# Eight transformer stages on eight cores: another order of the same steps on every engine, other PSUM banks, other filler matmuls

### What is the reference?

```python
# one attention stage; A3 multiplies the scores by an input and masks per head
q, k, v = split(x @ Wq + bq), split(kv @ Wk + bk), split(kv @ Wv + bv)
scores = einsum('bhqd,bhkd->bhqk', q, k) / sqrt(16)
scores = scores * attention_weights                 # A3 only
scores = where(mask, -inf, scores)                  # all but A4
out = merge(einsum('bhqk,bhkd->bhqd', softmax(scores), v)) @ Wo + bo
x = layernorm(x + out) * gamma + beta               # A5: layernorm of the sum goes on, the sum stays
...
x = x + gelu(x_norm @ w1 + b1) @ w2 + b2            # F1; F0 has relu, then a layernorm
```

### Which lines change?

Only the strings change. The orders of TensorE, VectorE, ScalarE and GpSimd hold the same steps as before; the order of the two stores stays. On TensorE, K of A4 goes from steps 138 and 143 (of 246) to steps 98 and 107, V of A4 from 141 and 153 to 141 and 178. On VectorE the two `k_eo` steps of A4 (two instructions each) go from places 123 and 124, right ahead of batch 0's sum that ends A3, to places 87 and 94, in A2's end. The `v` steps of A4 go from 140 and 142 to 126 and 156. Batch 1 leads from A3's end through A4, where batch 0 did. In A4 the transposes of the two batches alternate more, where all of batch 0's stood before batch 1's. The filler matmuls stood at steps 0, 12, 166, 216 and 236 (12, 3, 4, 2 and 2 of them). They now stand at 0, 145, 162 and 165 (12, 2, 3 and 4). Step 166 of before and 165 of after is the first transpose of A4; 145 and 162 lie in A3's end.

```diff
--- before.py
+++ after.py
@@ -221,42 +221,42 @@


 TENSOR = """
-00100110101001001000100011000010120312020010021000111002110010201110001001000030201030101000100100100000131000000101
-12000110000110110012100100001011201010300020000000100010101010003001000010001010300010020200100001002001111210001101
-10001000101010101030100020010000100010101010200002200030000010000000000013300012100010111011101110100001000010101010
-00000101101011111011101110020011101000010000001000101013101000100000000200001311121000001202011310021003120010001002
-1000000010100010010010001000
+00100010001000100000101004100010301312100312100100101102001002110010102002003000001020111010001000000000113112121000
+00013201100001100010010020011100003010301120001010000010000010101000100100000010221010041010000200300200100001100011
+01110000101110211110201100101000000000101110101001300000101210111011101101100100111001100000010000101010100001001010
+00121110201010011010000211100110000100010010000010001010101000100200130011100000110012100012000201101200011000011010
+0001000010100010001010000000
 """
 VECTOR = """
-00101011040012120100010000101010101000001010100010000000203012101200010000000012101110000m00001110000000001010101020
-30201g24000000001010101030000000000000301211101010001000201000001000001010101030200400030000021400100000100010130013
-00101210110010203000000010100000001000101010101020103004000102000010101010101010101000101000100000001000121013001311
-02101002000000100000001110010010101010000000001000
+00100200020210111210111110000010001001001010101000000000101112101010000000000001100034000010301000000000101010201032
+31261g0000000020300c201010101002030301000011111010101000003000000010001022201010201010020302000200101310101311101110
+10010000100010001000301010100010101000100000000000001010111110100201000000100010201010100010001000000000131110121110
+10000002000210010111000010000010101010000000001000
 """
 SCALAR = """
-00100110101001001010001101001000031301001001101000101010200000301020101000300100111000000000001001130000101010100000
-11100000001010100001001010001000000102000011001011100012001110101010000100101010010000010010000011000010130011101010
-10100000001010100000100410111010111002100000100010000000101010001000001012110012001011040201100200110010010010100010
-0100
+00101000100000100100031011101013111004110010010001001010010010312020301010000000101011000011100201000110001000100000
+11100000100010100000001001101000040001001001001011001000121010101010000100101010000201100210101110111010001001100001
+00001010100010010011101010101000100010001000020000000010001010001110000010101011001100100000020011000010010010001010
+0000
 """
 POOL = """
-10002024232220330031100021313020102000001010000010100000001010101010000010100000
+10000010250000201030102220002020212010003230103000101010001000100000100010001000
 """
 SYNC = """
 1000
 """

 PLACES = """
-01234567012345670243026735426173540261750463275104367512753012715276015427635041237654027135642071354265402715361536
-21045276043527106435720431642351702617241372413743576423576423567016705423136703167023514672305164237506154601753275
-463012463051273460517324
+01234567013254673203526743261743026173402167302671435203527461703567253607251307526307327326437261547036204762510510
+74102461025761402574132507146275431674125674012567140263517402635167435210610247105374615203746125074631402560731524
+162074316250734162507431
 """


 WARM = """
-c0000000000030000000000000000000000000000000000000000000000000000000000000000000000000000000000000000000000000000000
-00000000000000000000000000000000000000000000000000400000000000000000000000000000000000000000000000002000000000000000
-00002000000000
+c0000000000000000000000000000000000000000000000000000000000000000000000000000000000000000000000000000000000000000000
+00000000000000000000000000000200000000000000003004000000000000000000000000000000000000000000000000000000000000000000
+00000000000000
 """
```

### Where does the old version spend its time?

The page is one execution under the profiler, slowest core; times in us unless marked ns, Lnnn a source line. Parts: engine busy times, 40 slices in busy tenths (PEclk is TensorE's granted clock), DMA queues, the critical chain, the costliest instruction groups (busy, mean ns, idle before and its releaser), DMA issues.

```text
span 187.1 us, 3928 instructions; the slowest of 8 cores (179.5 to 187.1 us)
## 1 busy us (share of the span) xinstructions
PE 165.5 (88%) x1415; PEld 125.5 (67%) x1415; DVE 114.5 (61%) x310; ACT 94.0 (50%) x278; POOL 34.4 (18%) x60
## 2 busy tenths in 40 slices
PE   8199799997989999999899998778896999987994
PEld 3096586865669998677576865456763776657983
DVE  2011955839988753669668999895726679465001
ACT  2033995349931532479435665125682248925520
POOL 3000000325608942100131001320001300014000
PEclk9969999999999999999999999965799999999999
DMA  5999999999979400000000000000000000000001
GB/s 101 161 329 304 238 301 343 238 313 305 286 258 350 177 0 0 5 0 0 5 0 5 0 0 4 0 0 0 0 4 2 0 4 0 4 0 0 4 0 56
DMA packets 4738, 17.75 MB, mean 95 GB/s; under 512 B 752, under 2 KB 2032, under 8 KB 3568
## 3 DMA queue, kind: packets, MB, share of 16 engines
q1 hardware_dynamic: 4432, 16.98, 29.3%
q10 hardware_dynamic: 288, 0.52, 2.3%
HBM read 17.24 MB, written 0.26 MB: 94 GB/s over the span
## 4 chain that ended last, share of the span: by engine, by line
PE 68%; DVE 12%; ACT 8%; issue 5%; DMA 4%; POOL 0%; SPq 0%; DVEq 0%; POOLq 0%
PE bank L682 20%; PE bank L675 16%; PE bank L668 16%; PE bank L724 7%; PE bank L715 4%; PE bank L737 4%; DMA x_hat<-in_x 4%; DVE neg_max L935 3%; ACT probs L848 2%; ACT probs L854 2%; DVE probs L941 1%; ACT weight L848 1%; DVE x_sum L980 1%; ACT k_eo_A L859 1%; DVE bn L986 1%
## 5 line engine op out<-in xcount | busy, mean ns | idle before, releaser
L935 DVE TENSOR_REDUCE neg_max<-bank 128x4 f32<-128x512 f32 x40 | 25.6, 682 | 17.2 <-PE bank L724 17.1
L854 ACT ACTIVATE probs<-bank 128x512 f32<-128x512 f32 x48 | 26.8, 611 | 4.9 <-PE bank L668 4.8
L848 ACT ACTIVATE probs<-bank,neg_max 128x128 f32<-128x128 f32 x80 | 22.5, 397 | 8.2 <-DVE neg_max L935 8.2
L668 PE MATMUL bank<-id,probs 128*128 128x128 f32 x160 | 22.8, 288 | 2.7 <-ACT probs L848 2.0
L668 PEld LDWEIGHTS bank<-id,probs 128*128 128x128 f32 x160 | 18.7, 148 | 7.8 <-ACT probs L848 3.0
L682 PE MATMUL bank<-x_t,weights_A 128*128 128x128 f32 x128 | 19.5, 307 | 1.2 <-ACT x_t L824 1.1
L682 PEld LDWEIGHTS bank<-x_t,weights_A 128*128 128x128 f32 x128 | 18.1, 217 | 3.7 <-issue 3.5
L614 POOL TENSOR_TENSOR root<-var_eps,halves 128x1 f32<-128x1 f32 x10 | 5.5, 548 | 75.2 <-DVE var_eps L994 75.1
L824 ACT COPY x_t<-bank 128x256 f32<-128x256 f32 x16 | 6.0, 373 | 23.9 <-PE bank L668 23.8
L724 PE MATMUL bank<-k_eo_A,q_t 32*128 32x256 f32 x192 | 15.1, 436 | 1.3 <-ACT q_t L837 1.3
L682 PE MATMUL bank<-x_t,weights_F 128*128 128x128 f32 x128 | 15.0, 276 | 0.6 <-ACT x_t L824 0.6
(11 more groups left out here) (88 smaller groups left out, 247.7 us busy)
## 6 DMA issues: line engine op xcount, KB each, us to landing
weights_F<-in_weights_F SPq DMA_DIRECT2D x2, 2052.0 KB, 21.7
weights_A<-in_weights_A SPq DMA_DIRECT2D x4, 1026.0 KB, 19.2
weight<-in_fside SPq DMA_DIRECT2D x2, 1024.0 KB, 19.9
rows_A<-in_rows_A SPq DMA_DIRECT2D x3, 512.0 KB, 22.0
weights_A<-in_weights_A SPq DMA_DIRECT2D x1, 1024.0 KB, 10.2
rows_F<-in_rows_F SPq DMA_DIRECT2D x2, 384.0 KB, 21.7
rows_A<-in_rows_A SPq DMA_DIRECT2D x1, 768.0 KB, 23.8
weights_A<-in_weights_A ACTq DMA_DIRECT2D x2, 256.0 KB, 7.0
```

The lines of the kernel that those rows point to most:

```text
L668: mm = nc.tensor.matmul(dst[:, 128 * c:128 * c + 128], src[:, 128 * c:128 * c + 128], id32[:], start=True, stop=True, is_transpose=True)
L848: ins = nc.scalar.activation(scores_at(x, s, j)[:, GH * j + n, :], src, ACT.Identity, bias=neg_max[x][:, j, n:n + 1])
L854: nc.scalar.activation(probs[x][:, slots(j), :].rearrange("p n q -> p (n q)"), bank((x, "T", s, j))[:], ACT.Exp).then_inc(done["exp"], 1)
L935: nc.vector.tensor_reduce(neg_max[x][:, j, :], src, AX_X, ALU.max, negate=True).then_inc(done["max"], 1)
```

### What were the times without the change?

| what | before |
|---|---|
| time, median of 3 runs | 187.18 us (187.07 to 187.59) |
| the profiled execution's own time | 188.84 us |
| its span, slowest core (core 1) | 187.1 us |
| spans of cores 0 to 7 | 183.0, 187.1, 180.7, 186.0, 179.5, 185.2, 182.7, 182.1 us |
| their mean granted clock | 0.981, 0.964, 0.991, 0.963, 1.000, 0.963, 0.991, 0.991 |
| busy on core 1: TensorE, VectorE, ScalarE, GpSimd | 165.5 (88%), 114.5 (61%), 94.0 (50%), 34.4 us (18%) |

### What did the forecast say?

The prediction took A3's end, the stage most touched, as bound by VectorE, with TensorE busy 88% of the span. It summed 187.2 - 1.0 (keys) - 1.7 (clock) = 184.5 us, range 181.3 to 188.3 us.

### Did it help?

Run time went down by 3.6%.

The change made the kernel faster: 180.55 us (median of 10 runs) against 187.34 us in the same session, a ratio of 0.9644 with a 95% interval of 0.9607 to 0.9681. The profiled execution took 182.03 us, its slowest core (core 1) 180.3 us. Some executions of every kernel run with a lower granted clock on a whole die (194 to 209 us), and the ratios are taken without them.

A forecast was written before the change was run, and what follows sets the result against it.

The forecast's parts named there:

- 1.0 us for VectorE's keys in A3: End of A3: moving A4's four key instructions to A2's end takes 1.65 us off the path, net about 1.0 us.
- 1.7 us for the clock: Behind A3: more fillers and fewer thin moments may keep cores 1, 3 and 5 from falling; likeliest mean gain 1.7 us.
- The 0.6 us that I had put against the gain: Some 0.6 us lost where moved keys delay batch 0's next steps and where a V copy of A4 moves in.
- TensorE is busy 88% of the span: Whole kernel: TensorE busy 88%, but the end of A3 called VectorE-bound, busy 13.80 of 15 us, then 7.27 of 8.
- The step that the final stage gives nothing: Final stage, from A5's last steps on: nearly as before, so no gain.
- The way to the other side: A3's end: TensorE has less to do, clock falls earlier or on all cores; about 188.5 us with a second fall.
- The other fall that was feared: Near 150 to 165 us: removed fillers at step 216 open another clock fall; half the size seen costs 2 us.

### Why was the prediction wrong?

The forecast was 184.5 us; it came to 180.55 us, a gain of 6.6 us where 2.7 us were forecast, outside the range. The direction was right; both terms that it was added up from, 1.0 us for VectorE's keys in A3 and 1.7 us for the clock, were not.

**The main cause** is that TensorE waits less, above all in A1 and A4, because steps that are ready now stand in its program order where it used to wait for the softmax. What has moved into A1's waits is gone from F0 and A2. At full clock A4 fell from 21.22 to 18.69 us, F0 from 15.36 to 13.71 us, A2 and A5 by 0.6 and 0.3 us; A3, where the forecast looked, by 0.2 us. It shows most directly in this: with two V projections of the context put back from A1 into F0 and A2, A1 stayed 21.94 us long and F0 and A2 grew by 0.81 and 1.00 us. These two steps are 1.8 of the 6.8 us; the rest is read from the stages' lengths and from the two halves of the change. The new order's A0 to A3 alone gave a ratio of 0.985, its A4 to F1 alone 0.979, and together they make the 0.964 of the whole. In the late half the gain shows in A4, 18.53 us at full clock where it was 21.22 us, with the other batch's steps and a held-back V projection in the waits of the leading batch. But it isn't A4's order alone: with the new order in A4 and before's from A5 on, A4 took 20.08 us, and from A3 to the end only 0.6 us were saved, where 2.4 us are saved with the new order in A5 and F1 too. There the leading batch's A5 begins ahead of the other batch's last products, in TensorE's waits at A4's end.

**The step that the four key instructions of A4, 1.65 us on VectorE, leave the path and save about 1.0 us net** was wrong. With A4's K projections and key instructions alone moved, the kernel took 187.2 to 188.3 us, ratio 1.005, and VectorE waited 1.55 us in their old place. I had taken a stretch in which VectorE was busy 13.80 of 15 us for one that VectorE bounds, and an instruction on the chain of waits for one whose removal shortens it. The chain went through the keys since VectorE works them in order; just behind them came the sum, whose input from TensorE ended at 110.31 us in before's own trace (core 4), when the keys ended at 110.36 us. The 0.6 us that I had put against the gain were too small as well: with A4's keys alone moved, A2 grew by 1.0 us. The Trainium skill, PSUM — Partial Sum Buffer, section "Engine vs sequencer instructions", says that the queues of ScalarE, VectorE and GpSimdE are strict FIFO and that matmuls start and complete in program order. The trace agrees: in the kernel with the keys moved TensorE sat for 1.24 us at a transpose that waited for ScalarE, and a V projection that needs only the context came behind it.

**The step that the clock gives 1.7 us, since three cores had fallen to 0.63 of it behind A3,** was wrong in what it compared. The price of a fall was right: these three cores needed 24.9 us for A4, the cores at full clock 21.2 us. But the mean granted clock of the eight cores went only from 0.981 to 0.983, and the cores at 0.99 or more went from 181.7 to 174.9 us by themselves. The slowest core stood some 5 us above them before (186.7 us, the median of four undisturbed executions) and 5.6 us after (180.55 us; a time is some 1.7 us more than a span in both), so the clock gave it nothing. The falls moved and shrank more than they vanished: core 1 of after fell at about 27 to 36 us, and four cores fell to 0.92 of the clock in A4, which cost them 1.5 us each (20.2 against 18.7 us). Core 4 of before had kept the clock all through, too, and took 179.5 us; the forecast compared only with the cores at 182.1 to 183.0 us. The mechanism was half right: without the fillers at A3's end every core fell, core 3 to 0.50 from 113 to 121 us, and the time was 1.0% longer than with them. But before's order already had fillers, and held the clock about as well (0.988 of it over four undisturbed executions, 0.989 over ten of after).

**What the sum left out** was the rest of TensorE's order, and with it most of the gain. "TensorE is busy 88% of the span" was taken as nearly full. The busy share counts each matmul until its modelled end. For 32 of them back to back on core 1 of before that is 0.28 us each, while all 32 take 3.57 us, 0.11 us each. So, as I read it, every interruption has a busy tail that is no work. On the two cores at nearly full clock the busy time fell from 161.2 to 158.4 us with the same steps and two filler matmuls fewer. The forecast put A4's K projections first and didn't ask which waits in A1 the other moved projections would fill, nor what A4's new order would do to TensorE's waits.

**The step that the final stage gives nothing** was right: F1 took 18.05 us and 18.11 us.

**The way to the other side**, that TensorE has less to do in A3's end and the clock falls on all cores, is what the new order did once its nine filler matmuls in A3's end were taken out. It cost 1.0%, not enough to take the gain away: as I read it, because much of the half clock lies where TensorE waits for the other engines anyway; that was not tried by itself. The other fall that was feared, in A5, for want of the fillers at step 216, came on no core of after's profiled execution.

Left open: the two halves' spans at high clock add up to 5.6 us of 6.8 us, of which 0.9 us more go to a longer A3 where old and new order meet. How the 1.9 us that come only with the new order from A5 on divide among orders, banks and fillers wasn't tried, and A0's share of some 1.2 us rests on medians of cores that differ by up to 4.5 us.

### What carries over to other kernels?

With in-order engines and two independent chains, price a reordering by what stands in each wait of the engine with the most work, stage by stage at equal clock: a stage that keeps its length and holds more work has paid. A step on the chain of waits is worth removing only if the input of the step behind it is there earlier; look for when that input lands. Where the slowest of eight cores is the metric, compare cores of equal granted clock before giving a gain to the clock.

### What the hardware did that I had not expected

17 us at half clock cost core 3 of the new order without its nine fillers in A3's end little: it took 178.3 us, 3.4 us more than the 174.9 us of after's cores at high clock. A core at 0.99 has at most 3.5 us at half clock, so there were some 13.6 us more of it; had TensorE's pace set every moment, they would have cost half of that, 6.8 us. The stages say the same: A3 and A4 of that core had a clock of 0.94 and 0.76, some 13 us at half speed, and took 47.4 us, where core 4 of after took 44.05 us at full clock.

A VectorE instruction with two inputs from SBUF can take twice its time beside a GpSimd one. GpSimd, then VectorE, core 1 of after:

```profile
121.13 0.73 POOL L639 TENSOR_TENSOR x_sum<-x_sum,rows_A 128x256 f32<-128x256 f32 x1
```

```profile
121.20 0.94 DVE L1021 SCALAR_TENSOR_TENSOR x_sum<-x_sum,root,rows_A 128x256 f32<-128x256 f32 x1
```

The same layernorm step took 0.47 us alone (at 117.06 us) and 0.94 us when it started inside GpSimd's 0.73 us addition; on core 1 of before none of this line's 16 instructions took more than 0.55 us. How much it loses depends on where it starts: beside a GpSimd addition of the same form and length one that started 0.31 us after it took 0.70 us, and one in before that started 0.45 us after it took 0.55 us. The one that started at 121.20 us ended at 122.14 us, 0.28 us after GpSimd's 121.86 us, so over half of its work came then. The Trainium skill, SBUF — State Buffer, section "SBUF: two separate sides", says that a VectorE op with two SBUF inputs and a GpSimd op that reads SBUF hold a shared port pair one at a time, the other blocking. The trace agrees in direction, but the measured time is shorter than such a block would give: one until GpSimd's end would have ended at 121.86 + 0.47 = 122.33 us, 0.19 us later than measured. Core 1 of after has three that took 0.94 us, at 121.2, 143.4 and 163.9 us; what they cost the kernel wasn't tried.
